# Four graph layers: parted contexts and feature copies, score products ahead of a mix, and a side product ahead of a context

### What does this kernel compute?

```python
# first stage, one inner layer (x 2)
u = einsum('bid,bjd->bij', h, h) / temper            # "own product"
delta = softmax(u) * adj
attn = delta / (sum(delta) + 1e-10)
hl, hs, hr = h @ wl.T + b_l, h @ ws.T + b_s, h @ wr.T + b_r
ctx = (attn * upper) @ hl + diag(attn) * hs + (attn * lower) @ hr
h = relu(layernorm(ctx) * g + beta)
# stages 2 and 3: multi-head attention of 12 heads; probabilities @ v is the "mix"
# last stage, one inner layer (x 2)
m_left, m_right = h @ W_left.T, h @ W_right.T        # "features"
u = (h @ m_left.T / temper) * upper_with_diagonal + (h @ m_right.T / temper) * lower   # "products"
delta = exp(u) * adj
ctx = (delta / (sum(delta) + 1e-10)) @ (h @ W_lin.T + b_lin)
h = relu(layernorm(ctx) * a + b)
# after each stage: x = layernorm(x + stage(x))
```

### What was edited?

Five edits of order and grain:

- features of the pairs 36 and 46 (PARTED): the copy out of PSUM of the first matrix is made in two parts, chunks 0 and 1, then chunk 2, and the second matrix's chunks wait for the part they overwrite;
- the products of the first pair (item 32) are issued in the attention stage, ahead of the mix of item 31, instead of behind it;
- the last contexts are made in two column halves, each waiting for its own half of the last bias addition;
- on VectorE the statistics of item 45 come ahead of that addition;
- in the first layer, step 4 alone: TensorE does the second side product of item 3 ahead of the context of item 2, and VectorE takes its work of that step in another order.

```diff
+        PARTED = (2 * RUN + 4, LAST - 1)
...
@@ TensorE, first stage, body
                     if n is not None:
                         own_product(n)
+                    if s == 4:
+                        side(n, 1)
                     if item(2) is not None:
                         context(item(2))
                     if n is not None:
-                        side(n, 1)
+                        if s > 4:
+                            side(n, 1)
...
@@ TensorE, features
-                    if m == 1:
+                    if m == 1 and first in PARTED:
+                        pe.wait_ge(parted_features_kept, PARTED.index(first) + 1)
+                    elif m == 1:
                         pe.wait_ge(*m_out[0].upto(first + 1))
...
                     for c in range(C):
+                        if c == C - 1:
+                            pe.wait_ge(*m_out[0].upto(first + 1))
                         feature_major(QK_AT, first, m, (c,)).then_inc(last_features, 1)
                     return
+                if first in PARTED and m == 0 and 0 in chunks:
+                    feature_major(QK_AT, first, m, (0, 1)).then_inc(parted_features, 1)
+                    return
+                if first in PARTED and m == 1:
+                    feature_major(QK_AT, first, m, (0, 1))
+                    pe.wait_ge(*m_out[0].upto(first + 1))
+                    chunks = (2,)
...
@@ TensorE, attention, body
                     if item(4) is not None:
                         score(item(4))
+                    if item(5) == 2 * RUN - 1:
+                        products(2 * RUN)
                     if item(5) is not None and not mixed_first:
                         mix(item(5))
...
@@ TensorE, last stage
+                def last_contexts():
+
+                    pe.wait_ge(*delta_parts_ready.upto(LAST))
+                    pe.wait_ge(*lin_kept.upto(LAST - 1))
+                    pe.wait_ge(*centred.upto(LAST - 2))
+                    for half, cols in enumerate((slice(0, D // 2), slice(D // 2, D))):
+                        pe.wait_ge(last_lin_kept, half + 1)
+                        for g in range(2):
+                            for j in range(2):
+                                keys = halves[g if j else 1 - g]
+                                last = nc.tensor.matmul(bank[halves[g], PAIR_CTX[j], cols], delta_t[keys, j],
+                                                        lin_values[keys, j, cols], start=True, stop=True)
+                    last.then_inc(ctx_ready.sem, 2)
...
-                    contexts(LAST - 1)
+                    last_contexts()
...
-                    if ended:
+                    if ended and first != 2 * RUN:
                         products(first)
...
@@ ScalarE
+                def keep_parted(first):
+                    if u_ready.has(first - 3):
+                        act.wait_ge(*u_ready.upto(first - 3))
+                    for begin, end in ((0, 2), (2, 3)):
+                        if end < C:
+                            act.wait_ge(parted_features, PARTED.index(first) + 1)
+                        else:
+                            act.wait_ge(*m_ready[0].upto(first + 1))
+                        at = slice(QK_AT + begin * 2 * P, QK_AT + end * 2 * P)
+                        kept = m_kept[:, first // 2 % 2, begin:end, :, :, 0]
+                        last = nc.scalar.activation(kept.rearrange("p c j g n -> p (c j g) n"),
+                                                    flat_bank[:, at].rearrange("p (x n) -> p x n", n=N), ACT.Copy)
...
-                    if batch is not None:
+                    if batch in PARTED:
+                        keep_parted(batch)
+                    elif batch is not None:
                         keep_features(batch, m)
...
@@ VectorE, first stage
+                def first_full_step(n, item):
+
+                    keep_own(n - 1)
+                    take_lo(item(0))
+                    take_logits(n)
+                    take_weights(split_at(0, 3))
+                    whole_context(n - 1)
+                    mask(n)
+                    scale_and_offset(n - 2)
+                    delta_of(n)
+                    ctx_statistics(n - 1)
+                    ctx_aggregate(n - 1)
+                    centre(n - 1)
...
                     if s < 4:
                         return begin(s)
+                    if s == 4:
+                        return first_full_step(item(1), item)
...
@@ VectorE, end
-                    nc.vector.tensor_tensor(lin_values[:, LAST % 2], bank[:, lin_bank(LAST), 0:D], layer_vector(LAST, 0),
-                                            ALU.add).then_inc(last_lin_kept, 1)
+                    for cols in (slice(0, D // 2), slice(D // 2, D)):
+                        nc.vector.tensor_tensor(lin_values[:, LAST % 2, cols], bank[:, lin_bank(LAST), cols],
+                                                layer_vector(LAST, 0)[:, cols], ALU.add).then_inc(last_lin_kept, 1)
...
                         residual(LAST - 2)
+                        z_statistics(LAST - 2)
                         keep_last_lin()
-                        z_statistics(LAST - 2)
```

More of the change, by code:

```diff
@@ L327, in four_graph_layers @@
         last_lin_kept = semaphore("last_lin_kept")
+        parted_features = semaphore("parted_features")
+        parted_features_kept = semaphore("parted_features_kept")
         last_features = semaphore("last_features")
@@ L734, in digcn_steps, with products @@
                 return body
+            def products(first):
+                if first != LAST - 1:
+                    pe.wait_ge(*m_out[1].upto(first + 1))
+                if masked_u_ready.has(first - 1):
+                    pe.wait_ge(*masked_u_ready.upto(first - 1))
+                else:
+                    pe.wait_ge(u_clean, 1)
+                pe.wait_ge(*xt_plain_ready.upto(first + 1))
+                us = first // 2 % 2
+                by_item = [(j, c) for j in range(2) for c in range(C)]
+                by_chunk = [(j, c) for c in range(C) for j in range(2)]
+                for j, c in by_chunk if first == LAST - 1 else by_item:
+                    bk, at = (LAST_BANKS.step * j, U_AT) if first == LAST - 1 else (PAIR_BANK, U_AT + j * P)
+                    if first == LAST - 1 and j == 1 and c == 0:
+                        pe.wait_ge(last_u_clean, 1)
+                    if first == LAST - 1 and j == 0:
+                        pe.wait_ge(last_features_kept, c + 1)
+                    for part, cols in enumerate((slice(0, N + N // 2), slice(N // 2, 2 * N))):
+                        for g in range(2):
+                            rows = slice(g * N + part * N // 2, g * N + (part + 1) * N // 2)
+                            both = m_kept[:, us, c, j, g].rearrange("p m n -> p (m n)")
+                            last = nc.tensor.matmul(bank[rows, bk, at + cols.start:at + cols.stop],
+                                                    whole(first + j)[:, c, rows], both[:, cols],
+                                                    start=(c == 0), stop=(c == C - 1))
+                last.then_inc(u_ready.sem, 2)
             def features(first, m, chunks=range(C)):
@@ L864, in relational_steps @@
             def relational_steps():
[L865 to L890, removed]
                 def transpose_deltas(first):
@@ L897, in transpose_deltas @@
                     last.then_inc(delta_t_ready.sem, 2)
+                def last_contexts():
[4 more added lines that the diff above has]
+                        pe.wait_ge(last_lin_kept, half + 1)
+                        for g in range(2):
+                            for j in range(2):
[3 more added lines that the diff above has]
+                    last.then_inc(ctx_ready.sem, 2)
                 def contexts(first):
                     pe.wait_ge(*delta_parts_ready.upto(first + 1))
[L902 to L906, removed]
+                    pe.wait_ge(*lin_kept.upto(first + 1))
                     if centred.has(first - 1):
@@ L1212, in keep_last_features @@
                                              ).then_inc(last_features_kept, end - first)
+                def keep_parted(first):
[4 more added lines that the diff above has]
+                            act.wait_ge(parted_features, PARTED.index(first) + 1)
+                        else:
+                            act.wait_ge(*m_ready[0].upto(first + 1))
[3 more added lines that the diff above has]
+                                                    flat_bank[:, at].rearrange("p (x n) -> p x n", n=N), ACT.Copy)
+                        if end < C:
+                            last.then_inc(parted_features_kept, 1)
+                        else:
+                            last.then_inc(m_out[0].sem, 2)
                 def keep_features(first, m):
```

### What does the profiler show before the change?

How to read it: one execution, slowest core, us unless ns; L and a number is a source line. 1 busy time by engine, 2 the same in 40 slices (tenths; PEclk the granted TensorE clock), 3 DMA queues, 4 the chain that set the end, 5 groups by cost and what they waited for, 6 DMA issues and landing times.

```text
span 357.9 us, 10402 instructions; the slowest of 8 cores (357.3 to 358.7 us)
## 1 busy us (share of the span) xinstructions
PE 344.0 (96%) x3820; PEld 310.9 (87%) x3820; DVE 264.1 (74%) x689; ACT 214.7 (60%) x463; POOL 185.9 (52%) x345
## 2 busy tenths in 40 slices
PE   8999999999999999999999999999999999999970
PEld 6987788888888999999999999999988989898860
DVE  3658789998996978888877777466654766477885
ACT  5746587675664464655466857684666464555365
POOL 6056546457577354444445668767734433345430
PEclk9999999999999999999999999999999999999996
DMA  7695415202202113113131311343133000001012
GB/s 187 164 233 164 92 56 127 85 7 49 72 9 70 30 28 94 29 51 95 28 94 28 87 37 29 94 119 71 36 82 83 15 4 17 15 4 59 19 44 88
DMA packets 21122, 24.10 MB, mean 67 GB/s; under 512 B 11344, under 2 KB 18000, under 8 KB 21072
## 3 DMA queue, kind: packets, MB, share of 16 engines
q1 hardware_dynamic: 20928, 23.25, 25.3%
q10 hardware_dynamic: 144, 0.20, 0.1%
HBM read 18.62 MB, written 1.57 MB: 56 GB/s over the span
## 4 chain that ended last, share of the span: by engine, by line
PE 91%; ACT 2%; DVE 2%; issue 2%; POOL 1%; DVEq 0%; POOLq 0%; ACTq 0%
PE bank L568 64%; PE bank L602 5%; PE bank L804 3%; PE bank L788 3%; PE bank L761 3%; PE bank L887 3%; PE bank L642 2%; PE bank L654 2%; PE bank L914 1%; PE bank L668 1%; PE bank L680 1%; PE bank L820 1%; POOL attn_work L1954 1%; PE bank L627 1%; PE bank L896 0%
## 5 line engine op out<-in xcount | busy, mean ns | idle before, releaser
L568 PE MATMUL bank<-xt_hi,w_hi 128*128 128x256 f32 x288 | 82.9, 288 | 0.5 <-ACT m_kept L1218 0.5
L568 PE MATMUL bank<-w_hi,xt_hi 128*128 128x384 f32 x231 | 83.1, 360 | 0.2 <-DVE attn_work L1507 0.2
L568 PE MATMUL bank<-xt_lo,w_hi 128*128 128x256 f32 x288 | 79.9, 278 | 0.0
L568 PE MATMUL bank<-xt_hi,w_lo 128*128 128x256 f32 x288 | 79.9, 277 | 0.0
L568 PE MATMUL bank<-w_hi,xt_lo 128*128 128x384 f32 x231 | 77.7, 336 | 0.0
L568 PE MATMUL bank<-w_lo,xt_hi 128*128 128x384 f32 x231 | 77.6, 336 | 0.0
L568 PEld LDWEIGHTS bank<-xt_hi,w_hi 128*128 128x128 f32 x288 | 54.1, 188 | 4.6 <-issue 4.4
L1954 POOL TENSOR_TENSOR attn_work<-attn_work,vec 128x384 f32<-128x384 f32 x32 | 33.7, 1072 | 40.9 <-ACT attn_work L1053 40.9
L568 PEld LDWEIGHTS bank<-xt_hi,w_lo 128*128 128x128 f32 x288 | 54.3, 188 | 0.0
L568 PEld LDWEIGHTS bank<-xt_lo,w_hi 128*128 128x128 f32 x288 | 54.2, 188 | 0.0
L568 PEld LDWEIGHTS bank<-w_hi,xt_hi 128*128 128x128 f32 x231 | 43.4, 188 | 10.7 <-issue 8.4
(11 more groups left out here) (190 smaller groups left out, 743.0 us busy)
## 6 DMA issues: line engine op xcount, KB each, us to landing
w_raw<-in_weights SPq DMA_DIRECT2D x18, 576.0 KB, 4.8
v_in<-v_kept_tile SPq DMA_DIRECT2D x64, 49.5 KB, 2.0
vec<-in_vectors SPq DMA_DIRECT2D x6, 288.0 KB, 4.5
normed<-in_x SPq DMA_DIRECT2D x8, 192.0 KB, 4.5
edges<-in_adj SPq DMA_DIRECT2D x48, 32.0 KB, 1.8
out<-normed SPq DMA_DIRECT2D x7, 192.0 KB, 2.1
vec<-in_vectors SPq DMA_DIRECT2D x2, 480.0 KB, 6.4
vec<-in_vectors SPq DMA_DIRECT2D x4, 192.0 KB, 4.5
```

The source lines that it names most:

```text
L568: last = nc.tensor.matmul(outp, l(c), r(c), start=(c == 0 and k == 0), stop=(c == C - 1 and k == 2))
```

### How fast was the old version?

| what | before |
|---|---|
| time, median of 3 runs | 360.49 us (360.33 to 360.76) |
| the profiled execution: its time, spans of its cores | 360.66 us; 357.3 to 358.7 us |
| TensorE (PE) busy | 344.0 us, 96% of the span |
| VectorE, ScalarE, GpSimd busy | 264.1, 214.7, 185.9 us |
| chain that ended last | PE 91%, ACT 2%, DVE 2%, issue 2%, POOL 1% |
| mean granted clock of TensorE, by core | 0.990 to 0.992 |

### What did the forecast say?

TensorE was taken to bound the kernel, busy 96% of the span, leaving only short waits to win; 0.44 - 0.24 - 0.1 - 0.4 - 0.2 = -0.5 us took 360.49 to about 360.0 us, range 359.3 to 360.7.

### What happened to the run time?

The edit hardly moved the run time (+0.27%).

The change made the kernel slower: 361.68 us against 360.63 us of the kernel before, medians of 17 runs each. The ratio is 1.0027 with a 95% interval of 1.002 to 1.0034; it and all later ratios and mean spans leave out the executions in the chip's slower state (3 of the 17 after). About 360.0 was forecast, so a loss of 1.05 us stands where a gain of 0.5 us was expected, and 361.68 us lies outside the range of 359.3 to 360.7.

A forecast was written before the change was run, and what follows sets the result against it.

The forecast's parts named there:

- The stall: First layer, item 3's second side product: starts at 30.83 as before, waiting for VectorE's copy; TensorE idles about 1.3 us.
- VectorE's new order keeps the later mask in time.: First layer: the mask is not late, so the wait of 0.21 us at 40.91 is swallowed by the delay.
- The net loss in the first layer: First-layer edit, item 2's context now behind item 3's side product: net loss of 0.44 us.
- the displaced context: First layer: item 2's context, which used to fill the time ahead of the side product, is pushed back by its 0.65 us.
- a later wait that the delay swallows: First layer: TensorE's wait of 0.21 us at 40.91 disappears in the delay.
- The other edits: Parted feature copies gain 0.24 and about 0.1 us, early score products 0.40, parted last contexts 0.2.
- the giving back that was forecast: Second feature-copy wait: won at 339, mostly given back at 342.3 at the last products; gain 0.06 to 0.24, say 0.1 us.
- the 0.2 that was forecast: Parted last contexts: come about 0.28 us forward, but the end follows ScalarE, busy until 348.76; gain 0.2 us.
- The way to the other side: First-layer stall makes VectorE's take_sides and item 4's mask late, costs 1.3 us and more: 360.7 us; slower had chance 0.08.

### Why was the prediction wrong?

The main cause of the loss is the first-layer edit, which puts item 3's second side product ahead of item 2's context on TensorE. It pushes that context back in full, and behind it an operation of VectorE (the mask) onto additions of GpSimd that hold it up. Alone on the kernel before the edit costs 1.5 us of the cores' mean span (359.0 against 357.5 us) and 1.25 us of the time (361.24 against 359.99 us). The other edits together gain 1.06 us (358.93 against 359.99 us). The whole is a loss of 1.05 us in the first comparison and of 0.73 us in a later one. The mean spans of the parts add up to the whole, 1.5 less 1.0 against 0.3, within 0.2 us; the times, 1.25 less 1.06 against 0.73, do so less well, and the reason is open.

- **The stall.** The prediction said that the side product cannot begin earlier, since it waits for VectorE's copy of another product of item 2 (the self term) out of the same bank, and that TensorE would idle about 1.3 us at the place. Both were right: it began 21.45 us after the first weight product before and after, and TensorE waited 1.33 us, where two waits of 0.24 and 0.23 us had stood. With that copy made three steps earlier in VectorE's order the stall fell to 0.4 us and 0.8 us came back.
- **The step that failed: "VectorE's new order keeps the later mask in time."** The net loss in the first layer was put at 0.44 us: 0.65 for the displaced context less 0.21 for a later wait that the delay swallows. Measured between landmarks it is 1.55 us: 0.9 us for the context behind the side product, 1.0 up to the next turn of deltas, where the mask was missing, and 0.3 won back in the step after. The mask of item 3 was not in time. VectorE works on the context ahead of the mask, and waited 2.22 us for TensorE to make it. So the mask fell on GpSimd's two bias additions, and its two operations, each with two SBUF inputs, took 0.79 and 1.03 us instead of 0.23 and 0.22. TensorE waited 0.72 us for the mask at the turn of the deltas. With the mask put ahead of the context in VectorE's order its operations took 0.23 and 0.22 us again, that wait was gone and 0.6 us came back (0.53 between the landmarks). With both repairs in, 1.43 us came back (1.35 between the landmarks).
- **It was the collision, not the order alone.** TensorE was ready for the turn at about 33.5 us. At its pace of before the mask would have ended near 33.0, in time (an estimate from its start at 32.60 and the 0.37 us that it took before); it ended at 34.35.
- **The displaced context was mis-sized too.** It was charged with 0.65 us, what a context takes in a chain of waits elsewhere in the layer. At its old place it took 0.87 us in the trace, and TensorE's idle time there grew by 0.86 us (1.33 less 0.24 and 0.23). The forecast idle time of 1.3 us does not follow from the terms named for it, 0.65 and the 0.23 of the wait for the copy, which give 0.88; the other wait of 0.24 us, ahead of the context, is not in the sum.
- **The lead of the mask over GpSimd was in the trace of before.** There the mask ended at 32.4 us on core 0 and GpSimd's additions began at 33.05, 0.64 us apart. Reckoned from the first weight product, the edit made the mask start 1.08 us later and the additions 0.24 us earlier. The prediction asked only whether VectorE had time, not what ran on GpSimd at that time, though in the trace of before an operation of VectorE on one column already took 0.96 us beside such additions and 0.16 us otherwise.
- **The other edits** (feature copies in parts, the first score products ahead of a mix, the last contexts in halves) were expected to gain 0.94 us and gained 1.06. The wait of 0.4 us ahead of the mix is gone. One of the two feature-copy waits (together 0.5 us) is gone and the other came back as 0.32 us at the last products, which is the giving back that was forecast. The wait for the last bias addition fell from 0.85 to 0.54 us, and ScalarE's wait for the last contexts from 0.20 to 0.03 us, the 0.2 that was forecast.
- **The way to the other side** was seen, a stall that makes the following VectorE steps late, but with the lateness of the context as its only reason, for the mask of item 4 and not of item 3 (at the turn of item 4's deltas no wait is left), and with 360.7 us too low a time.
- **The clock did not decide it.** In the first comparison the cores' mean clock was mostly 0.980 to 0.987, and the profile shows 0.81 of full speed from 17 us on for 8 to 15 us on six cores, whose way to the turn of item 4's deltas took 0.7 to 1.1 us longer. The same kernel in the later comparison never had it (0.988 and more on every core) and was still slower by a ratio of 1.0022. How much the stretch makes of the first difference stays open.

### What carries over to other kernels?

Before a product is moved ahead of another, look at what it has to wait for itself. If its own wait ends later than that of the work it overtakes, that work no longer fills the wait, and it is paid in full behind it (here 0.86 us of new idle time). When an operation of VectorE with two SBUF inputs is shifted by half a microsecond, look at what GpSimd does at its new time, since a short one (0.22 us) can wait for the whole of a long addition (1 us). Time several edits apart: here a gain of 1.0 us and a loss of 1.5 us stood in one change.

### What did the runs show of the hardware?

- VectorE's 0.22 us operations with two SBUF inputs took 0.79 to 1.03 us beside GpSimd additions of 1 us. In the kernel with the mask ahead, even a guard over a single column (0.15 us alone) took 0.96 us; it ended at 34.98 and the additions at 34.97, so the price was the remainder of GpSimd's instruction and not one of size. There GpSimd was held up too: its two additions took 2.30 us beside VectorE's operation on 384 columns with two SBUF inputs, against 1.97. An operation with one input in PSUM (0.62 us) was untouched.
- In the profiled execution of the changed kernel the granted clock fell to 0.81 of full speed on six of eight cores at 17 us, while TensorE was busy without a break, and returned to 1.00 between 25 and 32 us, by core. That lies between the two levels of 1.2 and 2.4 GHz, and the mean clocks of the other executions of that comparison, mostly 0.980 to 0.987 by core, fit such a stretch. The same kernel, compared a second time, never had it (0.988 and more on every core). Within it the start-to-start time of matmuls of 384 columns is 0.20 us against 0.17.
- The Trainium skill, page "TensorE: Matmul & The Clock Gate", section "Seeing it yourself", names a peak-current limiter of 13/16 for dense matmuls on several cores of a die, and says that it takes the whole die and holds while the load lasts. The value agrees (13/16 is 0.8125, the profile has 0.81). The rest does not, and the measurement decides: cores 0 and 1 stayed at 1.00 while cores 2 and 3 of the same die had 0.81, and it left core 4 between 24 and 26 us with that core's TensorE busy for 2.00 of 2.00 us, while core 3 kept it to 32 us.
